# Attention scores from per-head row strips instead of a masked key block, in a Trainium2 kernel

## The diff under test

`kmask`, its zeroing and its 60 DMAs go; `kstack` and `qstack` each have two buffers. A matmul of either kind now takes the 32 rows of its head alone, from `kstack` and `qstack`. An `S` unit is one head with both halves of the queries (two matmuls of 256 columns) instead of two heads with one half (one of 512). Where an `S` follows an `ST` in the order, both units are issued as one block: `ST` of head i and `S` of head i+2, matmul by matmul in turn, after the waits of both. VectorE's reduction has the same size. Nothing else of the order changes. A piece of the diff:

```diff
@@ order
-                if b == 0 and w[:2] == "ks":
-                    out.append(("KM", 0, int(w[2])))
...
-        b, j = divmod(q, groups)
-        if j % 2 and 0 <= b < batches - 1:
-            out.append(("KM", b + 1, j // 2))
@@ buffers
-        kstack = sb("kstack", [P, G, N], f32r)
-        kmask = sb("kmask", [P, G, HG, N], f32r)
+        kstack = [sb(f"kstack{i}", [P, G, N], f32r) for i in range(2)]
         qstack = [sb(f"qstack{i}", [P, G, N], f32r) for i in range(2)]
...
+        def head_rows(i):
+            return slice(Q * i, Q * (i + 1))
+        def s_head(k):
+            return (k + HG // 2) % HG
@@ SyncE
-                if e[0] == "KM":
-
-                    b, j = e[1], e[2]
-                    groups = slice(2 * j, 2 * j + 2)
-                    taken(sp, (f"ks{j}", b))
-                    if b == 0:
-                        sp.wait_ge(const_ready, j)
-                    else:
-
-
-                        sp.wait_ge(st_full, HG * (G * (b - 1) + 2 * j + 2))
-                    for i in range(HG):
-                        sp.dma_start(kmask[Q * i:Q * (i + 1), groups, i, :].bitcast(f32),
-                                     kstack[Q * i:Q * (i + 1), groups, :].bitcast(f32)).then_inc(kmask_ready[j], 16)
@@ GpSimd (and two more such memsets, and one of kmask[:, 0:2] on VectorE)
-            pool.memset(kmask[:, 2:4, :, :].bitcast(f32), 0.0).then_inc(const_ready, 1)
@@ ScalarE
-                    if b >= 1 and sent(j, b - 1):
-                        act.wait_ge(kmask_ready[j], sent(j, b - 1))
-                    if (b, j) == (0, 0):
-
-                        act.wait_ge(bg_full, full(e))
-                        act.wait_ge(kmask_zeroed, 1)
-                        for i in range(HG):
-                            rows = slice(Q * i, Q * (i + 1))
-                            ins = act.activation(kmask[rows, 0:2, i, :], bg(e)[rows, :].rearrange("p (g n) -> p g n", g=2),
-                                                 ACT.Copy)
-                        emptied(ins, e)
-                    else:
-                        copy(e, kstack[:, 2 * j:2 * j + 2, :], bg(e)[:].rearrange("p (g n) -> p g n", g=2))
+                    if b >= 2 and j == 0:
+                        act.wait_ge(st_full, HG * G * (b - 1))
+                    copy(e, kstack[b % 2][:, 2 * j:2 * j + 2, :], bg(e)[:].rearrange("p (g n) -> p g n", g=2))
@@ VectorE
-                    dve.tensor_reduce(mneg[m % 2][:, t, n % 2, 2 * half:2 * half + 2],
-                                      ps_s[(4 * n + k) % NS][:].rearrange("p (i k) -> p i k", i=2),
+                    dve.tensor_reduce(mneg[m % 2][:, :, n % 2, s_head(k)],
+                                      ps_s[(4 * n + k) % NS][:].rearrange("p (t k) -> p t k", t=T),
@@ TensorE
+            def scores_wait(e):
+
+                n, k = e[1], e[2]
+                b, g = step(n)
+                if g % 2 == 0 and k == 0:
+                    taken(pe, (f"ks{g // 2}", b))
+                    taken(pe, (f"qs{g // 2}", b))
+                if 4 * n + k >= NS:
+                    pe.wait_ge(s_free, 4 * n + k - NS + 1)
+
+            def scores(e, t):
+
+                n, k = e[1], e[2]
+                b, g = step(n)
+                rows = head_rows(s_head(k))
+                return pe.matmul(ps_s[(4 * n + k) % NS][:, t * N:(t + 1) * N],
+                                 qstack[b % 2][rows, g, t * P:(t + 1) * P], kstack[b % 2][rows, g, :],
+                                 start=(t == 0), stop=(t == T - 1))
+
+            def by_key_wait(e):
+
+                n, i = e[1], e[2]
+                if i == 0 and n % 2 == 0:
+                    pe.wait_ge(m_sent[n // 2 % 2], 64 * (n // 4 + 1))
+                if HG * n + i >= NST:
+                    pe.wait_ge(st_free, HG * n + i - NST + 1)
+
+            def by_key(e, t):
+
+                n, i = e[1], e[2]
+                b, g = step(n)
+                rows = head_rows(i)
+                return pe.matmul(ps_st[(HG * n + i) % NST][:, t * N:(t + 1) * N],
+                                 kstack[b % 2][rows, g, t * P:(t + 1) * P], qstack[b % 2][rows, g, :],
+                                 start=(t == 0), stop=(t == T - 1))
+
             pe.wait_ge(ident_ready, 1)
-            for e in ORDER:
+            for at, e in enumerate(ORDER):
                 what, b = e[0], e[1]
+                beside = what == "S" and at > 0 and ORDER[at - 1][0] == "ST"
...
+                elif beside:
+                    pass
                 elif what == "S":
-
-                    n, k = e[1], e[2]
-                    b, g = step(n)
-                    t, half = k // 2, k % 2
-                    if g % 2 == 0 and k == 0:
-                        if sent(g // 2, b):
-                            pe.wait_ge(kmask_ready[g // 2], sent(g // 2, b))
-                        else:
-                            taken(pe, ("ks0", b))
-                        taken(pe, (f"qs{g // 2}", b))
-                    if 4 * n + k >= NS:
-                        pe.wait_ge(s_free, 4 * n + k - NS + 1)
-                    pe.matmul(ps_s[(4 * n + k) % NS][:], qstack[b % 2][:, g, t * P:(t + 1) * P],
-                              kmask[:, g, 2 * half:2 * half + 2, :], start=True, stop=True).then_inc(s_full, 1)
+                    scores_wait(e)
+                    for t in range(T):
+                        ins = scores(e, t)
+                    ins.then_inc(s_full, 1)
                 elif what == "MT":
                     m = e[1]
                     pe.wait_ge(mnat_ready, m + 1)
                     transposes(e, [mnat[m % 2][:, t, :, :].rearrange("p a i -> p (a i)") for t in range(T)])
                 elif what == "ST":
 
-                    n, i = e[1], e[2]
-                    b, g = step(n)
-                    k = HG * n + i
-                    if i == 0 and n % 2 == 0:
-                        pe.wait_ge(m_sent[n // 2 % 2], 64 * (n // 4 + 1))
-                    if k >= NST:
-                        pe.wait_ge(st_free, k - NST + 1)
+                    pair = ORDER[at + 1] if ORDER[at + 1][0] == "S" else None
+                    by_key_wait(e)
+                    if pair:
+                        scores_wait(pair)
                     for t in range(T):
-                        ins = pe.matmul(ps_st[k % NST][:, t * N:(t + 1) * N], kmask[:, g, i, t * P:(t + 1) * P],
-                                        qstack[b % 2][:, g, :], start=True, stop=True)
-                    ins.then_inc(st_full, 1)
+                        last = by_key(e, t)
+                        if t == T - 1:
+                            last.then_inc(st_full, 1)
+                        if pair:
+                            ins = scores(pair, t)
+                    if pair:
+                        ins.then_inc(s_full, 1)
```

More of the change, by code:

```diff
@@ L71, in order @@
     steps, window = batches * groups, 4 * groups
-    out = [(w, 0) for w in ("cT", "ln1a", "ln1b", "K", "xT", "Q", "ks0", "ks1")] + [("KM", 0, 1), ("qs0", 0)]
+    out = [(w, 0) for w in ("cT", "ln1a", "ln1b", "K", "xT", "Q", "ks0", "ks1")] + [("qs0", 0)]
     background = [(at, w, 0) for w, at in BEFORE_0.items()]
@@ L263, in xattn_ffn_kernel @@
         nat_ready = [sem(f"nat_ready{i}") for i in range(2)]
-        kmask_ready = [sem(f"kmask_ready{j}") for j in range(G // 2)]
         s_full, s_free, mnat_ready = sem("s_full"), sem("s_free"), sem("mnat_ready")
@@ L275, in xattn_ffn_kernel @@
         nat_const = sem("nat_const")
-        kmask_zeroed = sem("kmask_zeroed")
         dve_chain, pool_chain = sem("dve_chain"), sem("pool_chain")
@@ L296, in taken @@
             eng.wait_ge(bg_free[TURN[e] % 2], TURN[e] // 2 + 1)
-        def sent(j, b):
-            return 16 * HG * (b + (j > 0))
+        def head_rows(i):
+            return slice(Q * i, Q * (i + 1))
+        def s_head(k):
+            return (k + HG // 2) % HG
         def step(n):
@@ L419, in _ @@
                     load_context(e[1] + 2)
-                if e[0] == "KM":
-                    b, j = e[1], e[2]
-                    groups = slice(2 * j, 2 * j + 2)
-                    taken(sp, (f"ks{j}", b))
-                    if b == 0:
-                        sp.wait_ge(const_ready, j)
-                    else:
-                        sp.wait_ge(st_full, HG * (G * (b - 1) + 2 * j + 2))
-                    for i in range(HG):
-                        sp.dma_start(kmask[Q * i:Q * (i + 1), groups, i, :].bitcast(f32),
-                                     kstack[Q * i:Q * (i + 1), groups, :].bitcast(f32)).then_inc(kmask_ready[j], 16)
-                elif e[0] == "MT":
+                if e[0] == "MT":
                     m = e[1]
@@ L488, in _ @@
                             .then_inc(raw_lo, 1)
-                        pool.memset(kmask[:, 4:6, :, :].bitcast(f32), 0.0).then_inc(const_ready, 1)
                 elif what in ("K", "Q"):
@@ L503, in _ @@
                         if which == 0:
```

(6 more changed lines are left out.)

## The computation

```python
x = x + attn(layernorm(x), ctx)
x = x + ffn(layernorm(x))
# attn: 32 heads of 8 numbers each, rotary positions on q and k
logits = einsum('bqhd,bkhd->bhqk', q, k) / sqrt(8)
w = softmax(logits, axis=-1)
attn = einsum('bhqk,bkhd->bqhd', w, v) @ Wout + bout
# ffn: squared-relu MLP 256 -> 1024 -> 256 plus a gated expert term, layer norm
```

## The kernel as it stood

| | before |
|---|---|
| median of two runs | 252.01 us |
| profiled execution: its own time / its span | 252.41 / 250.6 us |
| TensorE matmul busy | 221.3 us (88%) |
| VectorE / ScalarE / GpSimd busy | 168.5 / 141.3 / 105.0 us |
| `S` matmuls: number, columns, busy | 128 of 512 columns, 54.6 us |
| `ST` matmuls: number, columns, busy | 256 of 256 columns, 57.4 us |
| `PV` matmuls | 512 of 256 columns, 34.3 us |
| mean granted clock of TensorE | 0.945 of full |

### Profiler output for the unedited kernel

How to read it: one execution, slowest core, us unless ns; L and a number is a source line. 1 busy time by engine, 2 the same in 40 slices (tenths; PEclk the granted TensorE clock), 3 DMA queues, 4 the chain that set the end, 5 groups by cost and what they waited for, 6 DMA issues and landing times.

```text
span 250.6 us, 4919 instructions
## 1 busy us (share of the span) xinstructions
PE 221.3 (88%) x1754; PEld 175.7 (70%) x1754; DVE 168.5 (67%) x374; ACT 141.3 (56%) x284; POOL 105.0 (42%) x129
## 2 busy tenths in 40 slices
PE   2959768899999999999998999998889999778980
PEld 1856535677777787879786878877557886557980
DVE  6975889868886789684559974745998100572455
ACT  3256457597667675865646677464446967111520
POOL 7764465741238014474653136231324454332003
PEclk9995799999999999999999999999999999955897
DMA  7923131102201101010101110101000000000001
GB/s 200 376 74 84 47 108 44 26 23 59 51 19 30 44 3 48 0 48 0 47 0 43 46 47 0 46 3 45 0 27 21 5 0 3 0 0 22 3 21 42
DMA packets 12743, 10.68 MB, mean 43 GB/s; under 512 B 2992, under 2 KB 12336, under 8 KB 12720
## 3 DMA queue, kind: packets, MB, share of 16 engines
q1 hardware_dynamic: 11680, 10.37, 14.2%
q10 hardware_dynamic: 1040, 0.01, 0.2%
HBM read 5.13 MB, written 1.05 MB: 25 GB/s over the span
## 4 chain that ended last, share of the span: by engine, by line
PE 68%; DVE 18%; issue 6%; ACT 3%; POOL 2%; DMA 1%; POOLq 0%; DVEq 0%; ACTq 0%
PE ps_bg L956 18%; PE ps_bg L939 11%; PE ps_st L1037 11%; PE ps_o L1053 10%; PE ps_s L1021 9%; PE ps_dn L1109 9%; DVE mneg L837 7%; DVE stats L702 2%; DVE mnat L844 1%; PE ps_st L972 1%; DMA pos_sb<-in_fside_BxSx 1%; DVE mnat L845 1%; DVE by_token L710 1%; ACT kmask L612 1%; DVE rot_c L766 1%
## 5 line engine op out<-in xcount | busy, mean ns | idle before, releaser
L837 DVE TENSOR_REDUCE mneg<-ps_s 128x2 f32<-128x512 f32 x128 | 84.6, 684 | 35.9 <-PE ps_s L1021 35.1
L641 ACT ACTIVATE probs<-ps_st 128x512 f32<-128x512 f32 x128 | 73.3, 595 | 26.4 <-PE ps_st L1037 26.1
L1037 PE MATMUL ps_st<-qstack,kmask 128*128 128x256 f32 x256 | 57.4, 308 | 0.5 <-ACT probs L641 0.4
L1021 PE MATMUL ps_s<-kmask,qstack 128*128 128x512 f32 x128 | 54.6, 430 | 3.1 <-DVE mneg L837 1.9
L1037 PEld LDWEIGHTS ps_st<-qstack,kmask 128*128 128x128 f32 x256 | 40.0, 189 | 15.1 <-issue 9.5
L473 POOL TENSOR_SCALAR var_eps<-mv 128x1 f32<-128x1 f32 (+1 forms) x20 | 7.1, 353 | 75.1 <-DVE mv L705 74.9
L1053 PE MATMUL ps_o<-probs,vaug 128*32 128x256 f32 x512 | 34.3, 385 | 0.0
L1021 PEld LDWEIGHTS ps_s<-kmask,qstack 128*128 128x128 f32 x128 | 25.1, 197 | 7.1 <-DVE mneg L837 5.3
L956 PE MATMUL ps_bg<-x2nT,up 128*128 128x256 f32 x192 | 27.4, 297 | 1.0 <-ACT x2nT L573 1.0
L956 PEld LDWEIGHTS ps_bg<-x2nT,up 128*128 128x128 f32 x192 | 26.2, 203 | 2.0 <-ACT moe L672 1.4
L1109 PE MATMUL ps_dn<-down,inner 128*128 128x256 f32 x192 | 25.4, 283 | 0.2 <-DVE inner L341 0.2
(11 more groups left out here) (109 smaller groups left out, 312.4 us busy)
## 6 DMA issues: line engine op xcount, KB each, us to landing
kmask<-kstack SPq DMA_DIRECT2D x60, 64.0 KB, 2.1
x_sb<-in_x SPq DMA_DIRECT2D x4, 256.0 KB, 6.1
whole<-in_L_ffn_down_w SPq DMA_DIRECT2D x4, 256.0 KB, 5.0
qstack<-mT SPq DMA_DIRECT2D x64, 4.0 KB
result<-y_fin SPq DMA_DIRECT2D x8, 128.0 KB, 1.7
c_sb<-in_ctx SPq DMA_DIRECT2D x4, 128.0 KB, 2.2
oT<-in_L_ffn_up_w SPq DMA_DIRECT2D x1, 512.0 KB, 5.3
y_fin<-in_L_ffn_up_w SPq DMA_DIRECT2D x1, 512.0 KB, 7.0
```

Source lines behind the costliest of these rows:

```text
L641: act.activation(probs[n % 2][:, i, :, :], ps_st[k % NST][:].rearrange("p (t n) -> p t n", t=T), ACT.Exp, scale=SCALE).then_inc(st_free, 1)
L837: dve.tensor_reduce(mneg[m % 2][:, t, n % 2, 2 * half:2 * half + 2], ps_s[(4 * n + k) % NS][:].rearrange("p (i k) -> p i k", i=2), AX.X, A ...
L1021: pe.matmul(ps_s[(4 * n + k) % NS][:], qstack[b % 2][:, g, t * P:(t + 1) * P], kmask[:, g, 2 * half:2 * half + 2, :], start=True, stop=Tru ...
L1037: ins = pe.matmul(ps_st[k % NST][:, t * N:(t + 1) * N], kmask[:, g, i, t * P:(t + 1) * P], qstack[b % 2][:, g, :], start=True, stop=True)
```

## On the chip

The kernel now needs 3.0% more time.

The kernel takes 260.46 us after the change (median of 11 runs, 258.08 to 261.42), against 252.77 us before (10 runs beside them, 250.67 to 253.32). The ratio is 1.0296, 95% interval 1.0247 to 1.0345: slower by about 7.5 us. The kernel before runs at one of two levels, near 251 or near 253 us, and the ratios count the fast runs alone, so a ratio and the medians beside it can differ by up to 1%.

A forecast was written before the change was run, and what follows sets the result against it. The prediction took TensorE to bound the kernel from about 50 us on. From 252 us it took 21 for strips at once, added 25 for shape changes and 2 for waits, took 1.5 at the start: 256.5 us, 8 in 10 between 235 and 273.

The forecast's parts named there:

- the start: Start of the chain: four ScalarE copies into kmask, 2.4 us, become one of 0.6 us; 1.5 us saved.
- TensorE bounds the kernel from 50 us on: From about 50 us TensorE is busy nearly throughout, so a change of its own time reaches the end nearly in full.
- A pair falls from 0.46 to 0.24 us when its strips run at once: ST and S pairs: two strips at once save 0.22 us in each of 96 bound pairs, 21 us.
- A change of shape costs 0.17 us: Between full rows and strips: 146 of 166 new changes lie where TensorE bounds, at 0.17 us each; 25 us lost.
- Joint waits cost 2 us: Before each block: it waits for both score banks and may find one late; about 2 us lost.
- the bound part: The part from about 50 us where TensorE bounds, holding some 96 of 112 pairs and 146 of 166 new changes.
- The sum: Whole kernel: 252 - 21 + 25 + 2 - 1.5 = 256.5 us.
- The rival that the prediction named: Changes between full rows and a 32-row strip cost nothing; kernel near 230 us; chance of over 2% faster 0.29.

## Review

### Why the prediction was wrong: the start was hardly priced

The main cause of the slowdown is that score matmuls on 32 rows hold TensorE up at the start, before the first product with the values (PV). In the profiled executions that product starts at 53.03 us instead of 46.59, which is 6.4 of the 8.5 us by which the span grew. With everything of the change but full rows it starts at 45.59 us, and the whole kernel takes 251.54 us (ratio to before 1.0053, against 1.0296). With full rows in the 16 units of the first four steps alone it starts at 48.31 us. Of the chain of waits from 15 us to that product, TensorE has 25.8 us after the change and had 11.9 before; VectorE, which led there with 14.5 us, has 10.1. Behind it, from the first to the last such product, the change costs 2.7 us only (171.1 against 168.4), because the overlap of the strips there gives back nearly all (17.9 of 19.4 us) that the strips cost. What they cost there is, by an estimate, mostly the changes of the array's shape, between matmuls on all 128 rows and those on a strip of 32 rows or 32 columns: 64 more of them put into the kernel before took 7.9 us, and here 144 are new (230 instead of 64 in all, 22 of them ahead of the first PV), which makes some 18 us. The last part is 0.7 us shorter.

- *TensorE bounds the kernel from 50 us on.* Held in the main. But it is not bound everywhere: 64 changes of shape put into the kernel before cost 0.40 us per way in and out where they stand, 12.8 us in all, and 7.9 us at the end.
- *A pair falls from 0.46 to 0.24 us when its strips run at once, 21 us in all.* Right in kind and nearly in size: a pair took 0.43 us with the way in, 0.23 without. When the overlap was taken away by putting both units on one strip, the kernel took 21.9 us more, 17.9 of them between the first and the last PV. The forecast of the gain came from the value product's column strips, and row strips behave alike.
- *A change of shape costs 0.17 us, 25 us in all.* Measured were 0.20 us in and 0.15 to 0.18 out behind the blocks, and 0.40 for both ways around a lone small matmul. Between the first and the last PV the strips without their overlap cost 19.4 us (189.1 with both units on one strip, 169.6 with full rows), some of it clock. The page "TensorEngine Tiling (Array Packing)" of the Trainium skill states under Tiling Modes, Key Properties, that changing the tiling mode, not just the tile, drains TensorE; the traces agree, with these 0.40 us.
- *Joint waits cost 2 us.* With everything but the strips the part between the first and the last PV took 1.2 us more than before (169.6 against 168.4).
- *The step that failed: the start, which was to give 1.5 us.* Forecast was the saving of the copies into the masked keys alone; of 166 new changes of shape the 20 outside the bound part were put at nothing without a reason, and the clock was left as it was. Measured was a first PV 6.4 us later. The transposes behind the copies did start earlier, by 0.22 us, and with full rows the first PV came 1.0 us earlier than before (45.59 against 46.59 us). With strips there are 22 changes of shape ahead of it, and TensorE ran at 1.2 GHz for 33 us of it instead of 10. At that clock a score unit on a strip took 0.72 us and the four transposes behind it 1.04, where full rows took 0.43 and 0.85 in the kernel before. How the 7.4 us between 45.59 and 53.03 divide between shape and clock is not settled, as no run changed one without the other.
- *The sum, 4.5 us more.* Measured were 7.5 us. That the two lie so near is partly luck, as two errors offset each other: the bound part was forecast at 21 gained and 27 lost, 6 us in all, and measured at 2.7; the start was forecast at -1.5 and measured at +6.4.

The rival that the prediction named, shape changes that cost nothing and 230 us, is refuted by the 64 changes put into the kernel before: 259.95 us, 7.9 us more. Joint waits, the new order of issue and the lost DMAs are not the cause either, as the kernel that has all three but reads full rows takes 251.54 us.

### What to carry to other kernels

Price the start of a kernel too, where the changed engine does not bound yet: here it came to bound there, and that made most of the loss. And count blocks, not matmuls: here going to a strip and back costs 0.35 to 0.40 us, a pair of strip units at once saves 0.24, so a lone pair loses and two pairs side by side (0.45 us instead of 0.94) win. To bring pairs together, however, the engines that empty the banks have to keep up: with the same two banks of each kind, 70 fewer changes gave only 2.5 of some 10 expected us, as TensorE then waited for VectorE's 1.29 us of reductions. Before counting on a local price, ask for the share of it that reaches the end, which one cheap probe can tell: 32 small strip matmuls put into the kernel before cost 12.8 us where they stood and 7.9 us at the end, 62%.

### What the runs showed of the hardware

- Four strips run at once as two do: eight matmuls of 256 columns, two pairs side by side, took 0.45 us, and four of them 0.43. Four on one strip took 0.67. The page "TensorE: Matmul & The Clock Gate" of the Trainium skill, Part 3, describes such concurrency for different row groups; the traces agree. It also says there that matmuls start and end strictly in program order. Here the records differ: with both ST matmuls issued before both S, the first S was recorded at 111.83 us and the second ST at 112.04 us, and the time of the kernel was not different from that with turns (261.74 and 260.46 us). The measurement decides.
- The granted clock does not follow the busy share alone. From 20 to 50 us it was 0.50 with strips (TensorE busy 24.47 us) and 0.94 with full rows in the same program (23.98 us). With full rows only in the first four steps it was 0.85 from 20 to 30 us and 0.50 from 40 to 50 us, where the strips had begun, at 8.12 and 8.59 us busy of 10. Strips do not always go with half clock: in the kernel after the change it was at full speed from 54 to 231 us but for 3.4 us.
- A change between full rows and strips costs more at half clock: 0.29 us in and 0.19 out at 1.2 GHz (0.72 and 1.04 us against 0.43 and 0.85 with full rows), 0.20 and 0.15 at 2.4 GHz.
